# PixArt block: K and V fillers spread one quarter tile per head, loads reordered, modulation products moved, softmax sums on TensorE

### Which function is being tuned?

```python
# x (16,100,512), c = cond (16,512), context (16,722,512), all float32; 16 heads of 32
shift_a, scale_a, gate_a, shift_m, scale_m, gate_m = split(silu(c) @ W_mod + b_mod, 6)
q, k, v = split(modulate(ln(x), shift_a, scale_a) @ W_qkv + b_qkv, 3)
x = x + gate_a * (softmax(q @ k.T * scale) @ v @ W_proj + b_proj)      # self-attention
q_c = ln(x) @ W_qc + b_qc
k_c, v_c = split(ln(context) @ W_kvc + b_kvc, 2)
x = x + softmax(q_c @ k_c.T * scale) @ v_c @ W_cproj + b_cproj         # cross-attention, 722 keys
h = gelu(modulate(ln(x), shift_m, scale_m) @ W_mlp1 + b_mlp1)          # 512 -> 2048
x = x + gate_m * (h @ W_mlp2 + b_mlp2)
```

### What was edited?

It does the following in cross-attention and around it:

- K and V of batch entry 1 that are still to be made are cut in quarter tiles (one of the four 128-row chunks of the contraction, 3 matmuls), and one is placed behind each head from -7 to 20. Before, whole tiles (12 matmuls) stood behind a few heads. Features 2 and 3 of K of entry 1 have buffers of their own.
- The loads of MLP chunks 0 to 7, `cproj`, `mod4` and `mod5` stand behind the K stacks in SyncE's queue. Only the splits of chunks 0 to 3 are left in cross-attention; the high parts of 4 to 7 stand in LN(x2).
- The products `mod4` and `mod5` stand in LN(x2) instead of in cross-attention.
- GpSimd's additions go; the products with ones run over all six key tiles.
- The transposed maxima (`NT`) go to a free corner of the `TS` banks instead of a bank of their own.
- At the start, the short tile of the context is loaded and measured first, and the first V tile begins with the high part of the weights alone.

```diff
-LATE_LOW = ["v"] + list(range(8, MC))
+LATE_LOW = ["v"] + list(range(MC))
...
-    load("cproj", "mod4")
-
-    filler = {-7: keys(1, 1, 1), -5: values(1, 4), -3: values(1, 5),
-              8: keys(1, 2, 0), 10: keys(1, 2, 1), 12: keys(1, 3, 0), 14: keys(1, 3, 1),
-              5: [("mod", 4)], 7: [("modturn", 4)], 17: [("mod", 5)], 19: [("modturn", 5)],
-              28: [("cproj", 0)], 30: [("cproj", 1)]}
-    stacks = {HPF * f + HPF - 1: [("kstack", 1, f)] for f in range(FC)}
-    loads = {3: [0, 1], 6: ["mod5"], 16: [2, 3], 18: [4, 5], 20: [6, 7]}
-    splits = {10: 0, 12: 1, 20: 2, 21: 3, 23: 4, 25: 5, 27: 6, 29: 7}
+
+    filler = (keys(1, 1, 1) + [x for f in (2, 3) for half in range(2) for x in keys(1, f, half)] + values(1, 4) + values(1, 5))
+    stacks = {HPF * f + HPF - 1: ("kstack", 1, f) for f in range(FC)}
+    loads = {16: [0, 1], 17: ["mod5"], 18: ["cproj", "mod4"], 21: [2, 3, 4, 5, 6, 7]}
+    highs = {21: (0, 0), 22: (0, 1), 23: (1, 0), 24: (1, 1), 25: (2, 0), 26: (2, 1), 27: (3, 0), 28: (3, 1)}
+    later = {28: [("cproj", 0)], 30: [("cproj", 1)]}
...
+        if h in blocks:
+            s.append(("PV", blocks[h]))
         if (h + 3) % HPF == 0 and 0 <= (h + 3) // HPF < UNITS:
             s.append(("NT", (h + 3) // HPF))
-        if h in blocks:
-            s.append(("PV", blocks[h]))
-        if h >= 0:
-            s += filler.get(h, [])
-        s += stacks.get(h, [])
+        if filler:
+            s.append(filler.pop(0))
+            if filler and filler[0][0] in "KV":
+                s.append(filler.pop(0))
+        s += later.get(h, [])
+        if h in stacks:
+            s.append(stacks[h])
         for n in loads.get(h, []):
             s.append(("load", n))
-        if h in splits:
-            split(splits[h])
+        if h in highs:
+            s.append(("high",) + highs[h])
+        if h - 2 in highs:
+            s.append(("split",) + highs[h - 2])
...
-    s += [("x2turn", 0), ("x2turn", 1), ("x2_ln",), ("x2back", 0), ("x2back", 1)]
+    s += [("x2turn", 0), ("x2turn", 1), ("mod", 4)]
+    high(4)
+    high(5)
+    s += [("x2_ln",), ("modturn", 4), ("mod", 5)]
+    high(6)
+    high(7)
+    s += [("x2back", 0), ("x2back", 1), ("modturn", 5)]
...
-                if n == "mod4":
-                    sp.wait_ge(sm["qc_mm"], FC)
+                if n in ("mod4", "cproj"):
+                    sp.wait_ge(k_landed[1][2], K_DMAS)
+                    sp.wait_ge(k_landed[1][3], K_DMAS)
                 elif n == "mod5":
-                    sp.wait_ge(sm["mod_mm"], 5)
-                elif n == "cproj":
-                    sp.wait_ge(sm["proj_mm"], FC)
+                    sp.wait_ge(sm["cpv_mm"], FC)
...
-                pe.wait_ge(sm["sum_done"], HPF * (u + 1))
-                for part_sum in SUMS:
+                for t, (at_t, n) in enumerate(TILES):
                     for j in range(HPF):
-                        mm = pe.matmul(bank[j * HD:(j + 1) * HD, PV_BANK, FC * N:(FC + 1) * N], ones[:],
-                                       sums[:, (HPF * u + j) % SUM_BUFFERS, part_sum, :], start=(part_sum == SUMS[0]),
-                                       stop=(part_sum == SUMS[-1]), tile_position=(0, j * HD))
+                        mm = pe.matmul(bank[j * HD:(j + 1) * HD, PV_BANK, FC * N:(FC + 1) * N], ones[0:n, :],
+                                       probs[(HPF * u + j) % (2 * HPF)][0:n, t, :], start=(t == 0), stop=(t == CT - 1),
+                                       tile_position=(0, j * HD))
```

More of the change, by code:

```diff
@@ L32 @@
 CT = len(TILES)
+ORDER = [CT - 1] + list(range(CT - 1))
 HALF_AT = (0, 360)
@@ L56 @@
 HEADS = UNITS * HPF
-SUMS = (0, 1, 2)
-SUM_BUFFERS = 6
 def plan():
@@ L131, in plan @@
                 s.append(("NTsplit", m // HPF))
-        if h < 0:
-            s += filler.get(h, [])
-        else:
+        if h >= 0:
             s.append(("TS", h))
@@ L137, in plan @@
                 s.append(("ca", blocks[h - 1]))
+        if h in blocks:
+            s.append(("PV", blocks[h]))
         if (h + 3) % HPF == 0 and 0 <= (h + 3) // HPF < UNITS:
             s.append(("NT", (h + 3) // HPF))
-        if h in blocks:
-            s.append(("PV", blocks[h]))
-        if h >= 0:
-            s += filler.get(h, [])
-        s += stacks.get(h, [])
+        if filler:
[5 more added lines that the diff above has]
+            s.append(stacks[h])
         for n in loads.get(h, []):
             s.append(("load", n))
-        if h in splits:
-            split(splits[h])
+        if h in highs:
+            s.append(("high",) + highs[h])
+        if h - 2 in highs:
+            s.append(("split",) + highs[h - 2])
+    assert not filler
     load(8, 9)
@@ L158, in plan @@
             s.append(("hid_low", c - 1))
-    high(8)
-    split(8)
-    high(9)
+    for c in range(4, 7):
+        split(c)
     for c in range(MC):
@@ L167, in plan @@
             s.append(("hid_low", c + ahead - 1))
-        if 10 <= c + 8 < MC:
+        if c + 8 < MC:
             high(c + 8)
-        if 9 <= c + 7 < MC:
+        if c + 7 < MC:
             split(c + 7)
@@ L188 @@
 PIECE_BANKS = {"start": (0, 1, 6, 7), "self": (6, 7), "turn": (4, 6, 7), "norm": (5, 6, 7, 2, 3, 6),
-               "gap": (6, 7), "lead": (6, 2, 6), "cross": (7,)}
+               "gap": (6, 7), "cross": (7,), "tail": (7, 6)}
 def phase(x):
     if x[0] in ("mod", "modturn"):
-        return "start" if x[1] < 2 else "self" if x[1] < 4 else "cross"
+        return "start" if x[1] < 2 else "self" if x[1] < 4 else "tail"
     if x[0] == "K":
-        return "self" if x[1] == 0 else "norm" if x[2:] == (0, 0) else "gap" if x[2:] in ((0, 1), (1, 0)) else "lead" if x[2] == 1 else "cross"
+        return "self" if x[1] == 0 else "norm" if x[2:] == (0, 0) else "gap" if x[2:] in ((0, 1), (1, 0)) else "cross"
     if x[0] == "T":
@@ L200, in phase @@
     if x[0] == "V":
-        return "start" if x[1] == 0 else "norm" if x[2] < 3 else "gap" if x[2] == 3 else "lead"
+        return "start" if x[1] == 0 else "norm" if x[2] < 3 else "gap" if x[2] == 3 else "cross"
     return {"xturn": "start", "aturn": "self", "xback": "norm"}[x[0]]
@@ L213 @@
     LAST_OF[_p, BANK_OF[_s]] = _s
[L216 to L223, removed]
 def rsqrt_seed(dve, sem, base, mean_var, var_eps, half_bits, guess):
@@ L332, in emit @@
     mem = region("kv_place", 2 * 4096 + 4 * S * 2 + 2 * 2 * S + 16,
-                 [x for n in ("v", "k") for x in ((f"w{n}_hi", w2k, F32R), (f"w{n}_lo", w2k, F32R))]
+                 [x for n in ("k", "v") for x in ((f"w{n}_hi", w2k, F32R), (f"w{n}_lo", w2k, F32R))]
                  + [("c_hi", [P, FC, S], F32R), ("c_lo", [P, FC, S], F32R), ("k_hi", [P, 2, S], F32R), ("k_lo", [P, 2, S], F32R)],
-                 [x for n in ("v", "k") for x in ((f"w{n}_gap", w2k, F32), (f"w{n}_raw", w2k, F32))],
+                 [x for n in ("k", "v") for x in ((f"w{n}_gap", w2k, F32), (f"w{n}_raw", w2k, F32))],
                  slot_layout(range(8), "lo"), slot_layout(range(8), "raw"))
-    mem.update(region("v0_place", CT * D, [("v0", [P, CT, D], F32)]))
+    mem.update(region("v0_place", CT * D, [("v0", [P, CT, D], F32)], [("mod5_raw", w2k, F32)]))
     mem.update(region("stack_place", NH * S, [(f"mod{m}_raw", w2k, F32) for m in range(4)], [("k_stack", [ROWS, NH, S], F32R)],
@@ L343, in emit @@
     mem.update(region("proj_place", 4096, [("wproj_raw", w2k, F32), ("wqc_raw", w2k, F32)],
[L344 removed]
+                      [("k_hi_late", [P, 2, S], F32R), ("k_lo_late", [P, 2, S], F32R)],
+                      [("wcproj_raw", w2k, F32), ("mod4_raw", w2k, F32)]))
     mem.update(region("self_place", 6080,
@@ L354, in emit @@
                       + [(f"h_raw{i}", [P, T], F32) for i in range(3)] + [(f"h_parts{i}", [P, 2, T], F32R) for i in range(3)]))
-    mem.update(region("cross_place", CT * D, [("c_raw1", [P, CT, D], F32)],
+    mem.update(region("cross_place", CT * D + 480, [("c_raw1", [P, CT, D], F32)],
                       [("recip_c", [P, N], F32), ("ca_raw", [P, 2, N], F32), ("ca", [P, FC, T], F32),
-                       ("neg_top", [N, HEADS], F32), ("nt_parts", [N, 2, HPF, 2], F32R),
-                       ("sums", [P, SUM_BUFFERS, 3, N], F32)]))
+                       ("neg_top", [N, HEADS], F32), ("nt_parts", [N, 2, HPF, 2], F32R)]))
     neg_top, nt_parts = mem["neg_top"], mem["nt_parts"]
-    recip_c, ca_raw, ca, sums = (mem[n] for n in ("recip_c", "ca_raw", "ca", "sums"))
+    recip_c, ca_raw, ca = (mem[n] for n in ("recip_c", "ca_raw", "ca"))
     c_raw, v_ctx = [mem["c_raw0"], mem["c_raw1"]], [mem["v0"], mem["v1"]]
@@ L371, in emit, with k_parts @@
     bank = ctx.enter_context(nc.psum_tensor("bank", [P, 8, 512], F32))
-    M_BANKS, TS_BANK, PV_BANK, NT_BANK = (0, 4), 2, 6, 7
-    CPROJ_BANK = (0, 1, 4, 5)
+    nt_rows = bank[STACK:ROWS, 3, 3 * N:4 * N]
+    k_hi_late, k_lo_late = mem["k_hi_late"], mem["k_lo_late"]
+    def k_parts(bt, f):
+        hi, lo = (k_hi_late, k_lo_late) if (bt, f // 2) == (1, 1) else (k_hi, k_lo)
```

(83 more changed lines are left out.)

24 lines of the change are left out of this document (8 added, 16 removed).

### What did one profiled run look like?

The page is one execution under the profiler, slowest core; times in us unless marked ns, Lnnn a source line. Parts: engine busy times, 40 slices in busy tenths (PEclk is TensorE's granted clock), DMA queues, the critical chain, the costliest instruction groups (busy, mean ns, idle before and its releaser), DMA issues.

```text
span 287.6 us, 5338 instructions; the slowest of 8 cores (277.8 to 287.6 us)
## 1 busy us (share of the span) xinstructions
PE 245.2 (85%) x2074; PEld 217.7 (76%) x2074; DVE 148.2 (52%) x348; ACT 110.9 (39%) x240; POOL 61.8 (21%) x63
## 2 busy tenths in 40 slices
PE   0047999999999999999989986999879945999992
PEld 0045778658999997998779886988769835999992
DVE  2399310047566547432574655256932266668645
ACT  2042232145444432232144554245845304657630
POOL 0030000028100000000023323433854602125500
PEclk9999999999999999999975998679755985999999
DMA  6999999100065556106704599046700391000001
GB/s 153 280 336 361 333 304 312 71 0 0 2 144 131 82 141 142 27 15 156 285 9 108 125 312 193 23 103 211 285 2 0 137 389 63 0 2 0 0 2 57
DMA packets 13598, 38.09 MB, mean 132 GB/s; under 512 B 2790, under 2 KB 4966, under 8 KB 11758
## 3 DMA queue, kind: packets, MB, share of 16 engines
q1 hardware_dynamic: 13142, 37.64, 44.5%
q10 hardware_dynamic: 432, 0.11, 0.2%
HBM read 26.95 MB, written 0.41 MB: 95 GB/s over the span
## 4 chain that ended last, share of the span: by engine, by line
PE 68%; DVE 11%; DMA 8%; SPq 6%; ACT 4%; issue 2%; DVEq 0%; ACTq 0%
PE bank L273 8%; SPq L456 6%; PE bank L704 5%; PE bank L523 5%; PE bank L525 4%; PE bank L524 4%; DMA c_raw<-in_ctx_dram 4%; PE bank L787 4%; PE bank L280 4%; PE bank L539 3%; PE bank L721 3%; PE bank L679 3%; PE bank L540 3%; PE bank L541 3%; DMA k_stack<-k_lo 3%
## 5 line engine op out<-in xcount | busy, mean ns | idle before, releaser
L1228 POOL TENSOR_TENSOR sums<-probs 128x300 f32<-128x300 f32 x32 | 27.3, 856 | 111.3 <-ACT probs L901 111.2
L704 PEld LDWEIGHTS bank<-q_stack,k_stack 104*128 104x128 f32 x192 | 31.1, 234 | 5.0 <-ACT probs L901 2.3
L901 ACT ACTIVATE probs<-bank 128x300 f32<-128x300 f32 x64 | 24.7, 418 | 23.5 <-PE bank L704 22.0
L704 PE MATMUL bank<-q_stack,k_stack 104*128 104x100 f32 x192 | 32.0, 315 | 1.6 <-ACT probs L901 1.4
L1108 DVE TENSOR_REDUCE neg_top<-bank 100x1 f32<-100x724 f32 x32 | 28.5, 906 | 8.8 <-PE bank L679 8.7
L1209 POOL TENSOR_TENSOR mlp_lo<-mlp_raw,mlp_hi 128x512 fp32r<-128x512 f32 x16 | 20.7, 1315 | 23.1 <-ACT mlp_hi L809 23.1
L512 PE MATMUL bank<-identity,c_raw 128*128 128x128 f32 (+1 forms) x48 | 8.5, 339 | 19.3 <-DVE c_raw L977 18.1
L1025 DVE SCALAR_TENSOR_TENSOR k_lo<-bank,bias,k_hi 128x362 fp32r<-128x362 f32 (+1 forms) x16 | 9.5, 594 | 27.0 <-ACT k_hi L834 27.0
L539 PE MATMUL bank<-c_hi,wk_hi 128*128 128x362 f32 (+1 forms) x64 | 22.3, 349 | 0.6 <-ACT v L827 0.4
L512 PEld LDWEIGHTS bank<-identity,c_raw 128*128 128x128 f32 (+1 forms) x48 | 7.4, 184 | 19.7 <-issue 18.1
L679 PE MATMUL bank<-k_stack,q_stack 96*100 96x362 f32 x64 | 19.3, 394 | 3.5 <-DMA k_stack<-k_lo 2.4
(11 more groups left out here) (148 smaller groups left out, 507.2 us busy)
## 6 DMA issues: line engine op xcount, KB each, us to landing
mlp_raw<-in_w_mlp_dram SPq DMA_DIRECT2D x16, 512.0 KB, 6.7
mod_raw<-in_w_chunks_dram SPq DMA_DIRECT2D x6, 1024.0 KB, 19.0
k_stack<-k_hi SPq DMA_DIRECT2D x64, 90.2 KB, 2.4
k_stack<-k_lo SPq DMA_DIRECT2D x32, 90.2 KB, 2.2
c_raw<-in_ctx_dram SPq DMA_DIRECT2D x10, 256.0 KB, 6.1
wv_raw<-in_w_chunks_dram SPq DMA_DIRECT2D x1, 1024.0 KB, 14.3
wq_raw<-in_w_chunks_dram SPq DMA_DIRECT2D x1, 1024.0 KB, 21.4
wsk_raw<-in_w_chunks_dram SPq DMA_DIRECT2D x1, 1024.0 KB, 24.3
```

The costliest lines, as they stand in the source:

```text
L704: mm = pe.matmul(bank[0:n, TS_BANK + t // 3, (t % 3) * N:(t % 3 + 1) * N], k_stack[:, head, at_t:at_t + n], q_stack[:, head, cols(bt)], st ...
L1228: pool.tensor_tensor(sums[:, h % SUM_BUFFERS], p[:, 0:3, :], p[:, 3:6, :], ALU.add).then_inc(sm["sum_done"], 1)
```

### What were the times without the change?

| | |
|---|---|
| measured time, median of 3 runs | 290.14 us (287.76 to 290.54) |
| time of the profiled execution | 289.45 us |
| its span on the slowest core (core 0) | 287.6 us |
| spans of the 8 cores | 277.8 to 287.6 us |
| TensorE busy | 245.2 us, 85% |
| VectorE, ScalarE, GpSimd busy | 52%, 39%, 21% |
| chain that ended last, share of TensorE | 68% |
| mean granted TensorE clock, core 0 | 0.915 |

### What was expected?

TensorE was taken to bound cross-attention, losing much time to its clock. Terms 2.5 + 6 + 2 + 2 + 0.5 - 4.5 - 0.5 gave 8 us saved: 282 us predicted, range 275.5 to 288.5 us.

### Faster or slower?

New time over old: 0.9612, so faster.

The changed kernel takes 277.96 us (median; 277.26 to 279.02), against 289.4 us before: a ratio of 0.9612 with a 95% interval of 0.9547 to 0.9677, or 11.2 us less. The ratios in this document leave out executions that ran over 1.5% above the fastest of their kernel; the medians include them.

What follows compares the result with a forecast made beforehand.

Steps and rivals of the forecast that it cites:

- The bound: In cross-attention TensorE bounds the kernel, and much of its time there is lost to its clock rather than to work.
- the cause of the low clock: In cross-attention, low stretches follow stretches with waits, such as TensorE idling 2.37 us for a group's last K stack DMA.
- the clock: In cross-attention, about half to three quarters of 10 us of low clock comes back, some 6 us saved.
- the late K stack: In cross-attention, removing large loads from ahead of the K stacks ends TensorE's wait, about 2.5 us saved.
- The 6.6 us: Cross-attention, 204 to 218 us: TensorE busy for 11.8 of 14 us at granted clock 0.53, losing about 6.6 us.
- smaller gaps: In cross-attention, an even filler leaves TensorE fewer gaps, about 2 us more saved.
- The start: At the kernel's start, the change gives perhaps 0.5 us.
- The sums on TensorE: In cross-attention, sums over six tiles instead of three, in eight groups, cost about 4.5 us more on TensorE.
- The mod products: Taking the two mod products out of the loaded stretch of cross-attention is worth about 2 us.
- The MLP: At the MLP's head, the splits of chunks 4 to 7 may cost 0.5 us.
- The forecast's way to a slower kernel: Cross-attention: late MLP weights stall ScalarE, TensorE starves, its clock falls; about 294 us. Slower by over 1%: chance 0.10.

### Why the forecast held, and which of its terms were wrong

**The main cause.** The gain is that TensorE runs through the first 16 heads of cross-attention without a long wait and at its full clock. From the first score product to the product with V for heads 12 to 15, the kernel took 54.8 us before and 44.3 us after (means of 8 cores), 10.5 us of the 11.4 us by which the mean span fell. In that stretch the low clock cost at most 6.0 us before and 0.2 us after, and TensorE was idle for 4.8 us before and 2.4 us after. Two parts of the change are both needed for it. With whole tiles as filler in place of quarters, all else as changed, the kernel took 287.9 us, 9.8 us more than the change. With 2 MB of unused loads put ahead of the K stacks (the copies of four heads' keys that the score products read) it took 288.6 us, 10.0 us more. With both it took 295.4 us. That is slower than the kernel before, so these costs hold inside the changed kernel and don't divide the 11.2 us between the two parts.

**The bound was read rightly, the cause of the low clock only in part.** The forecast said that TensorE sets the pace there and that much of its time was lost at its lower clock. On core 0 the granted clock had been 0.50 from 148 to 155 us; now it is 1.00 from 137 to 188 us. Averaged over the cores the clock cost at most 13.9 us of cross-attention before and 6.4 us after: 7.5 us back, where about 6 were forecast. But the forecast let the low stretches follow the wait for the late K stack. Core 0 waited for it at 177.9 us, and its clock had fallen at 146.8 us, where heads without filler had TensorE wait 0.67 us for VectorE. With whole tiles in the changed kernel no core waited longer than 0.3 us for a stack, and yet the clock cost at most 6.4 us up to the product with V for heads 12 to 15. So the uneven filler alone brings a low clock, and by the trace the first low stretch of the kernel before is of that kind; why so short a wait was enough there stays open. The 6.6 us that the forecast counted as lost from 204 to 218 us also take in 2.2 us in which TensorE was idle.

A late K stack brings the low clock as well. In the run with 2 MB of unused loads ahead, 7.69 us of waiting for a K stack were followed by the six products of a head in 1.28 us instead of 0.73, at a granted clock of 0.50 (164 to 173 us), the lower of its two levels (1.2 and 2.4 GHz). The Trainium skill, in "TensorE: Matmul & The Clock Gate", section "HAM oscillation — how this bites in real kernels", describes a kernel in which each wait for a DMA sends the next products back to the low clock. By that rule the clock falls at such a wait, and the trace agrees: in that run's window from 162 to 176 us, around the wait, core 0 has a clock of 0.63.

**The waits.** The forecast gave 2.5 us to the late K stack and 2 us to smaller gaps. It took the first from core 0; on the mean of the cores the waits for K stacks were 1.7 us before and are 0.1 us now. TensorE's idle time in cross-attention fell from 9.2 to 6.0 us, 3.2 us in all, so this was somewhat too much.

**The start was the term that was mis-sized most.** I gave it perhaps 0.5 us, without a working. With the natural order of the context tiles and the full wait of the first V tile put back, the kernel took 281.0 us, so the start is worth 3.0 us; the first product with W_q stands 4.2 us earlier on the mean of the cores. In the run with the start put back, TensorE waited 1.27 us for the low part of the V weights and the next products started about 0.42 us apart instead of 0.23; seven products so cost 3.1 us instead of 7 x 0.23 = 1.6 us. On the mean of the cores the first 24 products of V are through 4.0 us earlier in the changed kernel than with the start put back: 1.3 us since the first transposes start earlier, 1.2 us from the stretch between them and the first V product, where the wait for the weights lay, and 1.5 us from the pace of these products. The row of the windows didn't give the pace away: there the granted clock reads 1.00 in the kernel before from 24 to 50 us, although the products of its first V tile stand 0.43 us apart.

**The sums on TensorE were over-priced.** I gave them 4.5 us. With GpSimd adding again, the kernel took 275.9 us, so they cost 2.6 us (0.4 to 4.8 by the intervals). On TensorE itself a group of sums takes 1.03 us now and took 0.56 us before, so eight groups cost 3.8 us, near the price. The profile with GpSimd adding again, of an execution of 279.1 us, shows where the rest may go: it gains 2.5 us in heads 16 to 23 and loses 2.2 us in the four heads behind, where TensorE waited 5.62 us for ScalarE on core 0, and ScalarE 5.21 us for MLP weights. They landed at 199.1 us there, and at 197.3 us in the changed kernel, so an earlier TensorE did not bring them earlier. That this is what cuts the gain in the other executions is not shown.

**The mod products.** They were forecast to return 2 us. No run isolates them. Work at full clock in cross-attention (busy time less the clock's loss) rose by 1.6 us, from 68.0 to 69.6; with 3.8 us of added sums this leaves about 2 us, as an estimate, for what moved out.

**The MLP** was forecast to lose 0.5 us; from its first hidden to its last output product it takes 41.0 us instead of 40.1, so it lost 0.9.

**The other side.** The forecast's way to a slower kernel was that the MLP weights land late and stop ScalarE between exponentials. It is real and partly there: from the product with V for heads 12 to 15 to the last one the kernel now takes 37.0 us instead of 35.3, at a clock of 0.69 on core 0 from 188 to 210 us. It wins when the loads move alone: in the kernel before, with the same MLP and `mod5` weights loaded behind the K stacks and only their splits and the `mod5` product moved to suit, it took 291.3 us, 2.2 us more. There TensorE was idle up to 6.11 us behind ScalarE, and the lead of 4.1 us at the product with V for heads 12 to 15 was gone. The change escapes this; that it also speeds up the heads ahead and splits only four chunks in cross-attention instead of eight are the likely reasons, and no run tests either.

So the total (8 us forecast, 11.2 us measured) was short mainly by the start (2.5 us), the clock (1.5 us) and the sums (1.9 us), against waits that gave 1.3 us less than thought, and losses after the sixteenth head that had no term in the sum. These figures come from runs and from traces side by side, so they add up only roughly; that the misses partly cancel is luck.

### What carries over to other kernels?

A wait of TensorE can cost more than its length: behind 7.69 us of waiting the products ran at half the pace. Not every wait does this (core 7 of the kernel before waited 1.56 us for a K stack and read a clock of 1.00 for the next 10 us), so when you price a wait, look at the spacing of the products after it. A filler pays by how evenly it lies: the same 28 quarter tiles cost 9.8 us more as seven blocks. Look for low clock where small products run without filler, and not only behind the longest wait. When large loads are moved behind small urgent copies, follow the first user of the moved loads as well: here the move alone made the kernel slower.

### What did the runs show of the hardware that was not expected?

- K stack copies of 90 KB land in a median of 2.2 us alone and in 4.1 to 4.8 us with 2 MB of loads ahead of them on the same queue. The kernel before, with as many bytes ahead, waited 2.37 us on core 0 (0 to 3.3 us over the cores); that the wait grows to 7.69 us because the even filler makes the heads ahead faster is argued.
- In the changed kernel TensorE stands still in the middle of a head's six products, without a wait that the profile names, just behind the issue of the late loads. Core 2, from the timeline:

```profile
188.23 0.31 PE L720 MATMUL bank<-q_stack,k_stack 104*128 104x100 f32 x1 [0.17 <-ACT probs L916]
191.39 1.02 PE L720 MATMUL bank<-q_stack,k_stack 104*128 104x100 f32 x5 [2.84 <-issue]
```

Four of the eight cores have such a gap, of 1.4 to 2.8 us, and the DMA engines of core 2 are busy at 0.98 in the window from 188 to 204 us. Busy DMA engines alone don't explain it: with the sums back on GpSimd and the same late loads, core 4 has them at 1.00 in that window, and no core has such a gap over 1 us. The cause is open; whether instructions come late through busy DMA engines was not tried. The low clock at the end of cross-attention begins there on core 2.
